# The expert layer's norm moved from the end of a step into the q and k products of the next

### Which function is being tuned?

```python
x = layernorm(x1)                       # x1: residual stream before the second attention
x = x + attention(...)                  # "ACC" below
h = x * rsqrt(mean(x * x) + 1e-5) * w   # the expert layer's norm, "norm 4"
logits = h @ router_w + router_b        # 7 routed experts
probs = sigmoid(logits)
scores, idx = top_k(probs, 2)           # two experts for a token
out = shared(h) + sum_k scores_k * expert_idx_k(h)   # then added to x and x1
```

### Which lines change?

The whole of norm 4, but for the addition of the projection to ACC, leaves the end of the step. In the next step VectorE does its statistics and its scaling ahead of the first rotation; TensorE's transposes come behind the q and k products of tile 0 (tiles 0 to 2 of the norm) and between those of tile 1 (tile 3 of the norm); the router's product comes behind tile 1, and the logits and counts inside tiles 2 and 3. The routing on VectorE moves from behind the rotation of tile 0 to behind that of tile 1. On ScalarE the copies to XET follow the first Square, and the sigmoid (a tanh) comes ahead of the third Square. The final sum of ACC and X goes from VectorE to GpSimd. `finish()` does the whole norm by itself at its start.

```diff
+NORMS = {"first": (1, 2, 3, 0), "later": (4, 1, 2, 3, 0), "last": (4,)}
...
         def pe_project_D(pe):
...
-            pe_norm(pe, 4, 0)
             t_emptied(pe, ("heads", 1, NT - 1))
             pe_project_tile(pe, wo1, NT - 1, AOTD)
-            pe_norm(pe, 4, 1)
...
         def pe_A(pe, experts):
-            if experts:
-                pe_logit_parts(pe)
             for i in range(NT):
-                if i == 1 and experts:
-                    pe_logits(pe)
-                if i == 2 and experts:
-                    pe_counts(pe)
                 if i >= 2:
                     pe.wait_ge(rope_parts, 3 * (i - 1))
                     pe.wait_ge(qk_squared, i - 1)
                 pe_A_qkv(pe, i, 0)
+                if i == 1 and experts:
+                    pe_norm(pe, 4, NT - 1)
+                if i == 2 and experts:
+                    pe_logits(pe)
+                if i == 3 and experts:
+                    pe_counts(pe)
                 pe_A_qkv(pe, i, 1).then_inc(qk_done, 1)
+                if i == 0 and experts:
+                    for j in range(NT - 1):
+                        pe_norm(pe, 4, j)
+                if i == 1 and experts:
+                    t_emptied(pe, ("norm", 4, NT - 1))
+                    pe_logit_parts(pe)
...
             pe_project_D(pe)
-            for i in range(2, NT):
-                pe_norm(pe, 4, i)
...
         def pe_experts(pe):
+            for i in range(NT):
+                pe_norm(pe, 4, i)
+            t_emptied(pe, ("norm", 4, NT - 1))
             pe_logit_parts(pe)
...
         def v_A(v, experts):
+            if experts:
+                v_last_norm(v)
...
-                    if i == 0 and experts:
+                    if i == 1 and experts:
                         v_route(v)
...
+        def v_last_norm(v):
             for i in range(NT + 1):
                 if i < NT:
-                    v.wait_ge(proj_done, NT + i + 1)
-                    v.wait_ge(y_base, i + 1)
-                    v.tensor_tensor(ACC[:, i], ACC[:, i], ps[:, 2 + i], ALU.add).then_inc(x_added, 1)
-                    v.wait_ge(x_added, 2 * NT + i + 1)
                     v_stats(v, 4, i, ACC[:, i])
...
         def s_A(s, experts):
-            if experts:
-                s_logit_parts(s)
             for i in range(NT):
                 b0 = 2 + 3 * (i % 2)
-                s.wait_ge(qk_done, i + 1)
+                if i == 1 and experts:
+                    s_last_norm(s, NT - 1)
                 if i:
                     s_rms(s, i - 1)
+                if i == 2 and experts:
+                    s_route(s)
+                s.wait_ge(qk_done, i + 1)
                 s.activation(SQ[:], ps[:, b0:b0 + 2, :].rearrange("p b (h d) -> p (b h) d", d=HD),
                              ACT.Square).then_inc(qk_squared, 1)
                 if i == 0 and experts:
-                    s_route(s)
+                    for j in range(NT - 1):
+                        s_last_norm(s, j)
+                if i == 1 and experts:
+                    s_logit_parts(s)
...
+        def p_last_norm(p, link):
+            for i in range(NT):
+                p_rstd(p, link, 4, i)
+
+            for i in range(NT):
+                p.wait_ge(n_xn, norm_count(4, i))
+                p.tensor_tensor(ACC[:, i], ACC[:, i], X[:, i], ALU.add).then_inc(y_base, 1)
```

More of the change, by code:

```diff
@@ L82 @@
 NEXT_AT = {52 + 3 * i: i for i in range(NT)}
-NORM_SLOT = {k: n for n, k in enumerate((1, 2, 3, 0, 4))}
+NORMS = {"first": (1, 2, 3, 0), "later": (4, 1, 2, 3, 0), "last": (4,)}
+NORM_SLOT = {}
 def norm_count(k, i):
@@ L104, in d_transposes, with use_tables @@
             yield ("norm", 0, NEXT_AT[u]), "act"
[L108 to L125, removed]
+STEP_USES = ([(("qk", i, z), ("act", "dve")[z]) for i in range(NT) for z in range(2)]
+             + [(("norm", 1, i), "dve") for i in range(NT)]
+             + [(("norm", 2, i), "act") for i in range(NT)]
+             + [(("y", i), "dve") for i in range(NT)]
+             + [(("norm", 3, i), ("act", "dve")[i == NT - 1]) for i in range(NT)]
+             + list(d_transposes())
+             + [(("heads", 1, i), "act") for i in range(NT)])
+LAST_USES = [(("norm", 4, i), "act") for i in range(NT)]
+T_INDEX, T_ENGINE, T_COUNT, T_BANK, T_BEFORE = {}, {}, {}, {}, {}
+def use_tables(part):
+    uses = {"first": STEP_USES, "later": LAST_USES + STEP_USES, "last": LAST_USES}[part]
+    for table in (NORM_SLOT, T_INDEX, T_ENGINE, T_COUNT, T_BANK, T_BEFORE):
+        table.clear()
+    NORM_SLOT.update({k: n for n, k in enumerate(NORMS[part])})
+    held, copies = {}, {"act": 0, "dve": 0}
+    for n, (key, engine) in enumerate(uses):
+        banks = (0, 1, 5) if key[0] == "p" or key[:2] in (("stack", 1), ("norm", 0)) else (0, 1)
+        copies[engine] += 1
+        T_INDEX[key], T_ENGINE[key], T_COUNT[key] = n, engine, copies[engine]
+        T_BANK[key] = banks[n % len(banks)]
+        T_BEFORE[key] = held.get(T_BANK[key])
+        held[T_BANK[key]] = key
 def build(nc, x_in, pack_in, packb_in, wqkv_in, tern_in, exp_in, tern_q, xg, yg, out):
@@ L1070, in v_normalize @@
             if k == 4:
-                v.wait_ge(d_pv, NU)
                 v.scalar_tensor_tensor(XS[:, i], ACC[:, i], RS[:, i, 1:2], cst("ln2row"), ALU.mult,
                                        ALU.mult).then_inc(n_xn, 1)
-                v.wait_ge(n_xn, norm_count(k, i))
-                v.tensor_tensor(ACC[:, i], ACC[:, i], X[:, i], ALU.add).then_inc(y_base, 1)
                 return
@@ L1191, in v_A @@
                 v_quantise(v, 1)
+            if experts:
+                v.wait_ge(y_base, NT)
             for i in range(NT + 1):
@@ L1521, in v_D @@
                                 ALU.mult).then_inc(y_base, 1)
+            for i in range(NT):
+                v.wait_ge(proj_done, NT + i + 1)
+                v.wait_ge(y_base, (NT if experts else 0) + i + 1)
+                v.tensor_tensor(ACC[:, i], ACC[:, i], ps[:, 2 + i], ALU.add).then_inc(x_added, 1)
+        def v_last_norm(v):
             for i in range(NT + 1):
                 if i < NT:
-                    v.wait_ge(proj_done, NT + i + 1)
-                    v.wait_ge(y_base, i + 1)
-                    v.tensor_tensor(ACC[:, i], ACC[:, i], ps[:, 2 + i], ALU.add).then_inc(x_added, 1)
-                    v.wait_ge(x_added, 2 * NT + i + 1)
                     v_stats(v, 4, i, ACC[:, i])
@@ L1626, in s_route, with s_last_norm @@
             s.activation(RT2[:], RT[:], ACT.Tanh, scale=0.5).then_inc(e_sig, 1)
+        def s_last_norm(s, i):
+            s_copy_bank(s, ("norm", 4, i), XET[:, :, tile(i)])
         def s_A(s, experts):
-            if experts:
-                s_logit_parts(s)
             for i in range(NT):
                 b0 = 2 + 3 * (i % 2)
-                s.wait_ge(qk_done, i + 1)
+                if i == 1 and experts:
+                    s_last_norm(s, NT - 1)
                 if i:
                     s_rms(s, i - 1)
+                if i == 2 and experts:
+                    s_route(s)
+                s.wait_ge(qk_done, i + 1)
                 s.activation(SQ[:], ps[:, b0:b0 + 2, :].rearrange("p b (h d) -> p (b h) d", d=HD),
@@ L1777, in s_experts @@
         def s_experts(s):
+            for i in range(NT):
+                s_last_norm(s, i)
             s_logit_parts(s)
@@ L1847, in s_D @@
                 s_copy_bank(s, ("heads", 1, i), AOTD[:, :, tile(i)])
[L1848 to L1851, removed]
         def pool_steps(p):
@@ L1872, in p_rstd @@
             r = [RS[:, i, j:j + 1] for j in range(4)]
-            if k > 1:
+            if k > 1 and k < 4:
                 p.wait_ge(n_xn, norm_count(k - 1, i))
-                if k == 4:
-                    p.wait_ge(y_base, i + 1)
+            if k == 1 and 4 in NORM_SLOT:
+                p.wait_ge(n_xn, norm_count(4, i))
             if k == 4:
@@ L1946, in p_A @@
             if experts:
+                p_last_norm(p, link)
                 p_scatter(p)
@@ L1995, in p_D @@
                         p_gather(p, 2 * (g - 1) + i // 2)
-            for k in (0, 4):
-                for i in range(NT):
-                    p_rstd(p, link, k, i)
+            for i in range(NT):
+                p_rstd(p, link, 0, i)
         def clear():
@@ L2260, in _ @@
                 def _(p):
+                    p_last_norm(p, pool_steps(p))
                     p_scatter(p)
@@ L2266, in build @@
         prologue()
+        use_tables("first")
         step(x_rows[1], None, False)
+        use_tables("later")
         for b in range(1, B):
             step(x_rows[b + 1], out_rows[b - 1], True)
+        use_tables("last")
         finish()
```

### Where does the old version spend its time?

How to read it: one execution, slowest core, us unless ns; L and a number is a source line. 1 busy time by engine, 2 the same in 40 slices (tenths; PEclk the granted TensorE clock), 3 DMA queues, 4 the chain that set the end, 5 groups by cost and what they waited for, 6 DMA issues and landing times. The chain is left out here.

```text
span 2100.9 us, 27324 instructions
## 1 busy us (share of the span) xinstructions
PE 1868.6 (89%) x9162; PEld 1223.6 (58%) x9162; DVE 1375.5 (65%) x2196; ACT 993.6 (47%) x1738; POOL 788.5 (38%) x1057
## 2 busy tenths in 40 slices
PE   7978665998999899898999899899899899899695
PEld 3446443695448555595447656597347666588342
DVE  5765699474663699576654599677654599667311
ACT  1412674463322697363232598264242498365031
POOL 1146276541220277471120167472110157472201
PEclk9989755998999999999999999999999999999898
DMA  6337200000213176210113067210022157310683
GB/s 254 119 107 228 81 0 21 1 2 1 100 46 121 39 250 207 95 32 21 59 72 119 32 230 246 90 42 21 33 98 90 56 195 263 113 41 22 264 291 105
DMA packets 55065, 221.05 MB, mean 105 GB/s; under 512 B 6289, under 2 KB 6289, under 8 KB 46993
## 3 DMA queue, kind: packets, MB, share of 16 engines
q1 hardware_dynamic: 45776, 195.19, 26.8%
q0 software_dynamic: 5120, 16.78, 2.4%
q10 hardware_dynamic: 4032, 7.34, 1.0%
HBM read 179.70 MB, written 39.58 MB: 104 GB/s over the span
## 5 line engine op out<-in xcount | busy, mean ns | idle before, releaser
L1969 POOL TENSOR_TENSOR Y<-Y,HC 128x1024 f32<-128x1024 f32 x116 | 273.8, 2361 | 174.9 <-DVE HC L1362 174.2
L1351 DVE TENSOR_TENSOR_SCAN HS<-DA,ps 128x1024 f32<-128x1024 f32 x128 | 292.4, 2284 | 24.2 <-PE ps L747 13.5
L1720 ACT ACTIVATE DA<-DL,AB,AN 128x511 f32<-128x511 f32 x256 | 193.9, 807 | 14.8 <-DVE HS L1351 13.5
L979 PE MATMUL ps<-ring,XBT 128*128 128x512 f32 x384 | 188.1, 596 | 0.0
L1837 ACT ACTIVATE PD<-ps,NMX 128x128 f32<-128x128 f32 (+3 forms) x256 | 135.1, 530 | 101.1 <-DVE NMX L1496 98.9
L537 PE MATMUL ps<-ring,XNT 128*128 128x512 f32 x384 | 176.4, 616 | 6.5 <-ACT VA L1667 4.3
L1496 DVE TENSOR_REDUCE NMX<-ps 128x1 f32<-128x128 f32 (+3 forms) x256 | 124.2, 486 | 62.4 <-PE ps L815 61.9
L833 PE MATMUL ps<-V,PTD 128*128 128x33 f32 x1280 | 164.2, 262 | 0.0
L833 PEld LDWEIGHTS ps<-V,PTD 128*128 128x128 f32 x1280 | 162.6, 192 | 0.5 <-ACT PTD L857 0.5
L655 PE MATMUL ps<-XNH,tern 128*128 128x512 f32 x352 | 139.6, 397 | 9.2 <-DVE tern L1251 5.5
L1362 DVE TENSOR_TENSOR HC<-HS,ps 128x1024 f32<-128x1024 f32 x120 | 143.2, 1196 | 0.0
(11 more groups left out here) (251 smaller groups left out, 4000.6 us busy)
## 6 DMA issues: line engine op xcount, KB each, us to landing
ring<-experts_dram SPq DMA_DIRECT2D x48, 1024.0 KB, 5.3
tern<-tern_q SPq DMA_DIRECT2D x33, 768.0 KB, 4.3
ring<-experts_dram SPq DMA_DIRECT2D x48, 512.0 KB, 5.5
RAW<-tern_dram SPq DMA_DIRECT2D x22, 768.0 KB, 4.8
ring<-wqkv_dram SPq DMA_DIRECT2D x4, 3072.0 KB, 11.9
XB<-xg SPq DMA_DIRECT2D x42, 256.0 KB, 3.8
yg<-YB SPq DMA_DIRECT2D x42, 256.0 KB, 5.0
tern_q<-tern SPq DMA_DIRECT2D x11, 768.0 KB, 6.8
```

Source lines behind the costliest of these rows:

```text
L979: last = pe.matmul(ps[:, g_bank(b)], XBT[:, b % 2, k], weights(b)[:, k * C:(k + 1) * C], start=(k == 0), stop=(k == NK - 1), skip_group_ch ...
L1351: v.tensor_tensor_scan(HS[:, q].rearrange("p j t -> p (j t)"), DA[:, q].rearrange("p j t -> p (j t)"), ps[:, 2 * q:2 * q + 2].rearrange("p ...
L1720: s.activation(DA[:, u % 2, jj, 1:T], DL[:, j, 1:T], ACT.Exp, scale=AN[:, j * NS + n:j * NS + n + 1], bias=AB[:, j * NS + n:j * NS + n + 1 ...
L1969: p.tensor_tensor(y, y, HC[:, q], ALU.add).then_inc(c_y, 1)
```

### How long did it take before?

| | |
|---|---|
| time, median of 3 runs | 2104.68 us (2101.46 to 2108.03) |
| profiled execution, its own time | 2103.13 us |
| its span | 2100.9 us |
| TensorE busy | 1868.6 us (89%) |
| VectorE busy | 1375.5 us (65%) |
| ScalarE busy | 993.6 us (47%) |
| GpSimd busy | 788.5 us (38%) |
| mean granted TensorE clock, share of full | 0.934 |

### Did it help?

Run time went down by 0.75%.

The changed kernel takes 2089.23 us (median of 6 runs, 2085.35 to 2093.31) against 2106.36 us before, a ratio of 0.9925 with a 95% interval of 0.991 to 0.994: 0.75% faster. In a second comparison it took 2090.82 us against 2103.72 us, 0.9929 (0.991 to 0.9949).

The account below looks back on a forecast made before the run. The prediction took a chain at the boundary, not an engine, to bound the kernel: three boundaries gain about 3.7 us each, 11 in all, the finish loses 4.5, net 6.7, giving 2098 us, range 2091 to 2104.5.

Parts of the forecast that it names:

- the norm's chain: At a step boundary: statistics, scaling, transposes and copies bind, not an engine; without them the next step begins 6.0 us earlier.
- The finish: After the last step: nothing hides the norm there, so 4.5 us are lost on the path that sets the end.
- The boundary: Between steps: each of three gains about 3.7 us, 11 us in all.
- 2.4 us of transposes and 0.7 us of waiting: In the next step's products: the price paid for the four moved transpose groups and a bank that ScalarE copies late.
- the last rotation: VectorE's last rotation in the step after the boundary: at 549.76 us before, forecast at about 546.
- The router's product: In the next step: 1.94 us at a low clock, may get back up to 0.9 us by running later.
- The way to a slower kernel: Each step: moved routing and table load hold up VectorE, boundaries gain nothing, finish's loss remains, 2109 us; slower had chance 0.09.

### Why was the prediction wrong about the size?

The main cause of the outcome: at each of the three boundaries between steps (one step for each sequence) TensorE no longer waits for the norm's chain ahead of the barrier. From the last addition to the next step's first product it is 2.27 us instead of 7.84, and the three steps take 1433.2 us instead of 1444.7. This is 11.4 of the 11.8 us between the two profiled spans. The finish, the experts of the last sequence behind the last step, was expected to give 4.5 us of it back; it took 150.6 us instead of 151.8. The forecast was 2098 us, 6.7 us less than before; measured were 2089.2 and 2090.8 us, 12.9 to 17.1 us less, below the range given. What these medians show beyond the 11.8 us of the spans is no more than the scatter of single executions, which is 8 us among the first six of the changed kernel.

- **The boundary was read rightly, its exact size in part by luck.** The prediction said that the chain of statistics, scaling, transposes and copies binds there, that the next step would begin 6.0 us earlier, that 2.4 us of transposes and 0.7 us of waiting would be paid in the products, and that each boundary would gain 3.7 us, 11 in all. Measured from the last addition, the step begins 5.6 us earlier, and that addition itself follows the one before it 0.4 us sooner, which makes the 6.0. The transposes took 2.3 us, the wait for the third was 0.81 us, and the steps gained 11.4 us in all (10.9 in a second execution). Luck is the last rotation, found at 546.00 as forecast: the last addition of the first step came 0.9 us later in this execution, and counted from it the rotation is some 4.6 us earlier, not 3.7. Luck is also the mean of 3.8 us for a step, which is made of 4.5, 2.5 and 4.5, the 2.5 from a step that lost 2.9 us to a lower clock in the attention; in the second execution it was 4.4, 3.6 and 3.0.
- **The router's product got its time back.** It was expected to win up to 0.9 us by running later. It took 1.94 us right behind the barrier and 1.07 us in the stream of products. With the new order alone, the norm left where it was, the kernel took 2102.9 us against 2103.7 before: what the order has to give is small, and the gain is not that of a better order.
- **The way to a slower kernel did not come.** The fear was that the moved routing and its table load would hold up VectorE. ScalarE's load (1.28 us) began at 531.01, and VectorE waited 0.70 us for the sigmoid behind it, where it had waited 0.30 before.
- **The step that failed is the finish.** The prediction said: 4.5 us are lost on the path that sets the end, since the router's product comes that much later behind the last addition. The product does come later, 13.4 us instead of 7.7, and so do the indices that say where each token's row goes, 27.0 instead of 21.7. But the prediction stopped there and put at nothing what comes next on the path: TensorE waited 6.8 us in the finish of before for the rows of the experts' tokens. These wait for the scatter, which ran while 9 MB of expert weights kept the DMA engines over 90% busy. The weights are issued behind the same barrier that the change brings forward: 24.5 us ahead of the indices, no longer 14.0. So the scatter lands in 2.7 us instead of 9.3, the rows' load is issued 12.4 us after the indices instead of 17.3, and TensorE waits 1.8 us for rows. With the weights held back until the router's product, all else as changed, the kernel took 2096.2 us, 5.4 more; the scatter took 8.6 us, and TensorE waited 7.0 us for the first rows.

The six traced executions tell the two terms of the finish apart. TensorE's waits for rows, taken off the time from the last addition to the end, leave:

| us | last addition to the end | TensorE's waits for rows | the rest |
|---|---|---|---|
| norm ahead: before | 151.8 | 6.8 | 145.0 |
| norm ahead: new order alone | 148.5 | 3.4 | 145.1 |
| norm ahead: put back, boundaries as changed | 148.0 | 3.1 | 144.9 |
| norm inside: changed kernel | 150.6 | 1.8 | 148.7 |
| norm inside: changed kernel again | 151.6 | 2.0 | 149.5 |
| norm inside: weights held back | 157.6 | 7.0 | 150.6 |

With the norm ahead the rest is the same within 0.2 us. So the serial norm does cost the finish 3.6 to 5.7 us, about the 4.5 that were forecast; what the forecast lacked is the shorter wait for rows. That wait differs from execution to execution with the norm ahead (3.1 to 6.8 us), and so the payback does: 1.3 us better than before in the first pair of profiles, 2 to 4 us worse than the two executions with the shorter waits. In the median it comes out even: with the last norm put back ahead of the finish and the boundaries left as changed, the kernel took 2091.5 us, 0.7 more than with the whole change, which is within the scatter of the executions. What sets the length of the wait with the norm ahead is open.

The trace agrees with the Trainium skill here. Its page "DMA: Bandwidth & Descriptors", section "Issuing engines are not separate DMA queues", says that transfers started by the scalar, sync or gpsimd engine all run on the same 16 DMA engines and interleave. Here the weights go out on SyncE's queue and the scatter on GpSimd's, and the scatter's landing goes from 2.7 to 8.6 us when only the start of the weights is moved.

### What carries over to other kernels?

Work that only a later stage needs should not stand ahead of a barrier: give it to engines that are free under the first products of the next stage, and price the gain as the gap in the critical engine's timeline, less the work moved into the stream. When a change brings a barrier forward, list everything that is issued behind it, transfers above all; a bulk load that starts earlier can be out of the way of the small, dependent transfers that come after it, as here. A delay counted up to one product is not yet a loss: follow the path to the next thing that the bound engine really waits for.

### What did the runs show of the hardware that was not expected?

A scatter of eight indirect transfers landed in 2.7 us each (median) when the 9 MB of weights had landed before it (two executions), and in 8.3 to 9.3 us while they were still under way (four executions).

The granted clock fell once in a while in the attention's first score products, though TensorE's waits since the indices were no longer than 1.14 us. Windows of the changed kernel, from the last addition to the indices and from there to the start of the next residual, in the first and the second step with experts (window, its length, busy us of TensorE, its weight loads, VectorE, ScalarE and GpSimd, mean granted clock, where 1.00 is the upper of its two levels, 2.4 GHz, DMA share, GB/s):

```profile
505.31:545.36 40.05, 36.98 (x118) 17.15 (x118) 30.15 (x70) 11.86 (x16) 10.66 (x13) 0.96 0.00 1
545.36:608.70 63.34, 59.87 (x330) 30.17 (x330) 36.12 (x59) 25.80 (x35) 18.89 (x24) 1.00 0.28 108
982.70:1021.05 38.35, 35.28 (x118) 16.57 (x118) 30.17 (x69) 11.86 (x16) 10.66 (x13) 1.00 0.00 0
1021.05:1087.28 66.23, 63.08 (x330) 31.30 (x330) 36.12 (x59) 26.01 (x35) 18.90 (x24) 0.95 0.27 104
```

In the second step the first products had the full clock from the start and gained 1.7 us, and the attention then lost 2.9 us at 0.95. Its first score products took 6.81 us there, 4.72 in the first step:

```profile
563.02 4.72 PE L620 MATMUL ps<-QT,KT 32*128 32x512 f32 x32 [0.83 <-DVE KT L1120]
```
```profile
1038.72 6.81 PE L620 MATMUL ps<-QT,KT 32*128 32x512 f32 x32 [0.83 <-DVE KT L1120]
```

The run with the weights held back shows the same in its second step: the full clock ahead, then score products of 6.78 us and 66.2 us for the stretch. In the other ten steps with experts of the changed kernel, its repeat and its two variants the first stretch had 0.96 and the attention took 63.3 us. But the kernel with the new order alone had two such dips (66.2 us in its first and third step) with 0.88 granted ahead in all three of its steps. In the three steps of the kernel before there was none. So neither the move of the norm nor the mean clock ahead settles it, and its cause is open. It is worth 2.9 us wherever two single executions are compared, less 1.7 us where the first products had the full clock.
